# Small work in four banks at the two ends, and statistics moved by some steps

## The chip, the cores and the metric

One NeuronCore of one Trainium2 chip. The metric is the device time of one execution in microseconds, a median of several runs. One execution was also profiled.

## The reference, cut to what matters

A language-model tower of one layer over 16 sequences of 1024 tokens, with 256 channels:

```python
h = table[tokens] + bias                                  # embedding
h = h + attention(layernorm(h))                           # 16 heads of 16 channels, all 1024 keys
h = h + experts(layernorm(h))                             # 16 experts, top 2, capacity 2560 each
# attention: qkv = x @ w_qkv.T + b; softmax(q k^T / 4) v; @ w_out.T + b
# experts: sigmoid gate, top 2, weights normalised; a token's rank in its expert by a running
# count in token order; ranks over the capacity are dropped; gelu(x w1) w2; weighted sum
```

All in float32. The order of tokens decides the ranks, so the sequences are routed one after the other.

## The kernel before, in words

The kernel has two blocks. The first does embedding, attention, gate and routing, and scatters the normalised rows of every token to the slots of its two experts in DRAM. The second runs the experts over those slots and adds the results to the output rows. The change touches the first block alone.

The first block is written out by hand as *windows*, one per sequence and one more at either end: window w from -1 to 16, each of 128 *steps* t. Each engine runs through the same loop over windows and steps with its own work, and semaphores alone hold the engines together. In window w, `cur` says that sequence w has its attention now, `prv` that sequence w-1 is finished (output projection, second norm, gate, routing), `nxt` that sequence w+1 is prepared (gather, embedding, first norm, q, k and v). In window -1 only `nxt` holds, in window 16 only `prv`; these two are the head and the tail, or the ends. Everywhere else attention fills the step: TensorE makes score blocks for the maxima (L789, into three banks `s1_ps`, 42 steps ahead of use), VectorE reduces them (L646), TensorE makes the scores less the maxima (L796, three banks `s2_ps`), ScalarE takes the exponential (L518), TensorE multiplies by v (L822, bank `o_ps`).

The heads of a sequence are four *units* of four heads. q and k of a unit are projected (L713), evacuated twice by ScalarE (L465, L467), split into a high and a low part by GpSimd (L389), and copied by twelve DMAs of SyncE into stacked layouts `q_stack` and `k_stack` (L315, L317). Two further rows of each stack hold the maxima and a constant -1. The constant is written by eight memsets on VectorE at the very start (L683), two per unit.

Beside that stands *small work*, at even steps given by a table: turning the heads' outputs (L707), projecting q, k and v, turning normalised rows (L697, `x_turn`, `on_turn`, `x2_turn`), output products (L740, `out`), gate (L749, L755), ranks (L763), and turning the maxima (L726, `max_turn`, after GpSimd has split them at L375 and L377). All of it uses one PSUM bank, `m_ps`: before each piece TensorE waits until the piece before it has been taken out by ScalarE or VectorE (`taken`). Many of the table's entries are idle in windows -1 and 16, and the banks `s2_ps` too.

The next sequence's rows come by eight indirect gathers of GpSimd (L395), one per tile of 128 tokens, all on one semaphore. GpSimd then adds the bias to all eight tiles in one instruction (L399); in window -1 VectorE does it (L662). The statistics of the first norm are made by VectorE at the steps of `STAT1_AT` (L534, L537), the root by GpSimd at `LN1_AT` (L362, L364), the eight rows from there on, one a step (L368; in window -1 by VectorE, L543). The second norm works the same way from `LN2_AT` = 80; the maxima of one unit are split by GpSimd at step 87.

GpSimd's order in a window is: scatters of the sequence before, splits of q and k, gathers, the embedding sum, maxima, first norm, second norm, copies into `h2` (L406) and `base` (L412). The expert choice is on VectorE in pieces at nine steps from 100 (`choose_experts`).

Of the kernel before, what the change touches and what calls it, by code (L numbers as in the profile page):

```python
# [5 lines left out]
P = 128  # L6
F32 = mybir.dt.float32
# [4 lines left out]
ALU = mybir.AluOpType  # L12
# [48 lines left out]
STAT1_AT = (18, 19, 22, 23, 32, 33, 34, 35, 36)  # L61
LN1_AT, LN2_AT = 38, 80
# [45 lines left out]
def attention_and_routing(nc, dram, NB, CAP):  # L108
# [5 lines left out]
    with ctx:  # L114
# [82 lines left out]
        emb_in = sem("emb_in")  # L197
# [81 lines left out]

        with nc.Block() as block:  # L280

            @block.sync
            def _(sp):
# [5 lines left out]
                def window(w, flags):  # L289
                    prv, cur, nxt = flags  # L290
                    for t in range(WIN):
                        g, o = t // STEPS, t % STEPS
                        if t == 0 and nxt:

                            wait(sp, emb_in, (w + 1) * 16 * NT)
                            sp.dma_start(tok[:, :], dram["tok"][w + 1]).then_inc(tok_in, 16)
# [9 lines left out]
                        if t == QK_AT[g] + 8 and here(flags, g + 2):  # L306
                            u, gb, b = w * G + g + 2, (g + 2) % G, w + (g + 2) // G
                            if w < 0:
                                sp.wait_ge(ones_s, PAIR * G)
                            wait(sp, split_s, u * 2 + 2)  # L310
                            wait(sp, s2_s, (u - G + 1) * SC)
                            for n in range(3):
                                for r in range(PAIR):
# [3 lines left out]
                                    sp.dma_start(k_stack[gb][rows, :].bitcast(F32),  # L317
                                                 qk_part[K_TERMS[n]][HALF + frm:HALF + frm + 32, :].bitcast(F32)).then_inc(stack_in[gb], 16)
# [13 lines left out]
            def _(pool):  # L332
# [46 lines left out]
                def window(w, flags):  # L379
                    prv, cur, nxt = flags  # L380
                    for t in range(WIN):
# [8 lines left out]
                        if t in GATHER_AT and nxt:  # L390
                            n = GATHER_AT.index(t)
                            if n == 0:
# [3 lines left out]
                                                    bass.IndirectOffsetOnAxis(ap=tok[:, n:n + 1], axis=0)).then_inc(emb_in, 16)  # L396
                        if t == EMB_AT and nxt and cur:
                            wait(pool, emb_in, (w + 2) * 16 * NT)
                            pool.tensor_tensor(emb[:, :, :], emb[:, :, :], b_tok[:, :].unsqueeze(1).broadcast_to((P, NT, C)),  # L399
                                               ALU.add).then_inc(emb_b, 1)  # L400
# [6 lines left out]
                        if t == BASE_AT and nxt:  # L407
# [3 lines left out]
                            wait(pool, emb_b, w + 2)  # L411
# [5 lines left out]
                        if 0 <= t - LN1_AT < NT and nxt and cur:  # L417
                            normalise(emb, mv1, rstd1, xn, xn_s, t - LN1_AT)
# [5 lines left out]
                        if 0 <= t - LN2_AT < NT and prv and cur:  # L424
                            normalise(h2, mv2, rstd2, xn2, xn2_s, t - LN2_AT)
# [24 lines left out]
            def _(act):  # L450
                def empty_small(t, w, flags):
# [5 lines left out]
                    b_before, g_before = w + (lu - 1) // G, (lu - 1) % G  # L457
                    if name == "qk":
# [6 lines left out]
                        act.activation(qk_full[:, cols], m_ps[:, :], ACT.Identity, bias=b_qk[:, gb:gb + 1]).then_inc(qk_fulls, 1)  # L465
                        wait(act, stack_in[g_before], (b_before + 1) * 192)
                        act.activation(qk_part[0][:, cols], m_ps[:, :], ACT.Identity, bias=b_qk[:, gb:gb + 1]).then_inc(qk_out, 1)  # L467
                    elif name == "v":
# [3 lines left out]
                                       m_ps[:, 0:C].rearrange("p (n h g d) -> p g (n h) d", n=2, g=2, h=HG),  # L472
                                       ACT.Copy).then_inc(v_s, 1)
                    elif name == "max_turn":
                        act.wait_ge(max_turn, u + 1)
                        wait(act, max_in[g_before], (b_before + 1) * 16 * PAIR)
                        act.activation(max_rows[:, :], m_ps[0:2 * HG * NT, 0:P], ACT.Copy).then_inc(max_rows_s, 1)
                    elif name in ("x_turn", "on_turn", "x2_turn"):
# [8 lines left out]
                                       m_ps[:, :].rearrange("p (c n) -> p c n", c=CC), ACT.Copy).then_inc(went, 1)  # L487
                    elif name == "gate":
                        if part == 0:
                            act.wait_ge(gate_mm, b + 1)  # L490
                            wait(act, gate_turn, b)
                            act.activation(gate_t[:, :], m_ps[:, 0:2 * P], ACT.Copy).then_inc(gate_t_s, 1)
                        else:
# [3 lines left out]
                                           m_ps[:, 0:2 * P].rearrange("p (n i e) -> p i n e", n=2, i=4)[:, :, :, 0:E_], ACT.Exp,  # L497
                                           scale=-1.0).then_inc(gate_s, 1)

                def window(w, flags):  # L500
                    prv, cur, nxt = flags
                    for t in range(WIN):
# [8 lines left out]
                        empty_small(t, w, flags)  # L511
                        if cur:
# [12 lines left out]
            def _(dve):  # L525
# [20 lines left out]
                def choose_experts(b, at):  # L546
# [589 lines left out]
```

## Time and profile before

| | |
|---|---|
| median of 3 runs | 4497.93 us (4493.56 to 4517.03) |
| the profiled execution | 4478.45 us |
| its span, first to last instruction | 4476.7 us |
| TensorE busy | 4276.0 us (96%) |
| VectorE busy | 3429.2 us (77%) |
| ScalarE busy | 2985.1 us (67%) |
| GpSimd busy | 1621.7 us (36%) |
| mean granted TensorE clock | 0.973 |

Attention starts in earnest near 127 us and its last step is near 3390 us; window 16 ends near 3474 us, and the rest is the experts. A window in between takes some 199 to 210 us. In the profile PE is TensorE, DVE VectorE, ACT ScalarE, POOL GpSimd, SP SyncE; L12 is line 12 of the kernel. A matmul's end is modelled, so a busy TensorE is not one at its peak. The granted clock is 1.0 at 2.4 GHz and 0.5 at 1.2 GHz.

### The profile page before, as it was taken

The numbers are of one execution on the slowest core, as the hardware profiler recorded it, in microseconds if no ns is written. First come the engines' busy times: TensorE is split into PE (matmuls) and PEld (weight loads), VectorE is DVE, ScalarE is ACT, GpSimd is POOL, SyncE is SP. The second block draws the span as 40 slices with busy tenths as digits, with TensorE's granted clock in tenths as the row PEclk, the third lists the DMA queues.
The fourth block names the chain that finished last, engine by engine and source line by source line (L and its number), as shares of the span: only waits on it lengthen the run. The fifth ranks groups of instructions, "written<-read, shape, count | busy, mean of one in ns | idle before, by whom it ended". The sixth has DMA issues, their size and how long they took to land. (4 is left out here: it accounts for less than half of the span.)

```text
span 4476.7 us, 73795 instructions
## 1 busy us (share of the span) xinstructions
PE 4276.0 (96%) x27340; PEld 2209.4 (49%) x27340; DVE 3429.2 (77%) x6619; ACT 2985.1 (67%) x5618; POOL 1621.7 (36%) x1352
## 2 busy tenths in 40 slices
PE   5999999999999999999999999999995899999998
PEld 2334343333333333433343333333332799999997
DVE  5888888888898888888888988888872455555543
ACT  0677877777777778777777777787873344444443
POOL 2212423332423324233334233242313355555555
PEclk7899999999999999999999999999996999999999
DMA  2777423222322223222223222232210555555554
GB/s 49 164 174 160 75 40 58 39 49 42 51 39 40 41 43 57 39 40 39 39 39 53 39 40 41 44 54 42 30 25 10 109 104 107 104 101 105 106 107 68
DMA packets 223990, 291.74 MB, mean 65 GB/s; under 512 B 36880, under 2 KB 189200, under 8 KB 223632
## 3 DMA queue, kind: packets, MB, share of 16 engines
q1 hardware_dynamic: 159120, 222.86, 27.1%
q0 software_dynamic: 64512, 64.16, 10.2%
q8 instruction: 218, 3.57, 0.4%
q14 instruction: 140, 1.15, 0.1%
HBM read 77.24 MB, written 135.33 MB: 47 GB/s over the span
## 5 line engine op out<-in xcount | busy, mean ns | idle before, releaser
L646 DVE TENSOR_REDUCE half_max<-s_ps 128x1 f32<-128x512 f32 x4096 | 2595.4, 683 | 376.1 <-PE s_ps L789 369.8
L518 ACT ACTIVATE probs<-s_ps 128x512 f32<-128x512 f32 x4096 | 2216.7, 598 | 654.5 <-PE s_ps L796 627.9
L789 PE MATMUL s_ps<-k_stack,q_stack 48*128 48x512 f32 x4096 | 1548.3, 458 | 54.5 <-DVE half_max L646 38.1
L796 PE MATMUL s_ps<-q_stack,k_stack 50*128 50x512 f32 x4096 | 1537.7, 453 | 7.9 <-DMA k_stack<-qk_part 6.8
L796 PEld LDWEIGHTS s_ps<-q_stack,k_stack 50*128 50x128 f32 x4096 | 646.0, 186 | 1192.2 <-ACT probs L518 940.2
L822 PE MATMUL o_ps<-probs,v_sb 128*32 128x512 f32 (+1 forms) x8920 | 1120.3, 574 | 0.4 <-ACT probs L518 0.4
L789 PEld LDWEIGHTS s_ps<-k_stack,q_stack 48*128 48x128 f32 x4096 | 635.8, 188 | 130.5 <-DVE half_max L646 109.5
L919 POOL DMA_INDIRECT out_rows<-y,token_of x320 | 520.9, 1628 | 473.2 <-DMA out_rows<-y,token_of 201.5
L389 POOL TENSOR_TENSOR qk_part<-qk_full,qk_part 128x512 fp32r<-128x512 f32 x128 | 164.2, 1282 | 1130.8 <-ACT qk_part L467 1130.5
L964 ACT ACTIVATE hid_full<-hid_ps 128x512 f32<-128x512 f32 x320 | 191.6, 599 | 542.8 <-PE hid_ps L1039 542.8
L1051 PE MATMUL y_ps<-w,hid 128*128 128x256 f32 x3840 | 479.5, 285 | 0.0
L1051 PEld LDWEIGHTS y_ps<-w,hid 128*128 128x128 f32 x3840 | 465.3, 192 | 0.1
L1039 PE MATMUL hid_ps<-rowsT,w 128*128 128x512 f32 x1920 | 454.4, 392 | 5.0 <-DVE rowsT L986 5.0
L1008 DVE TENSOR_TENSOR hid<-hid_full,hid 128x512 fp32r<-128x512 f32 x320 | 219.0, 692 | 257.0 <-ACT hid L965 257.0
L1039 PEld LDWEIGHTS hid_ps<-rowsT,w 128*128 128x128 f32 x1920 | 358.0, 190 | 77.0 <-issue 2.9
L822 PEld LDWEIGHTS o_ps<-probs,v_sb 128*32 128x32 f32 x8920 | 176.0, 108 | 390.4 <-issue 222.8
L440 POOL DMA_INDIRECT slot_rows<-xn,slot_at x256 | 253.5, 990 | 310.3 <-DVE xn L606 204.8
L713 PE MATMUL m_ps<-xnT,wqk 128*128 128x512 f32 x512 | 295.1, 660 | 2.0 <-ACT qk_part L467 1.4
L999 DVE TENSOR_TENSOR y<-y_ps,weight_of 128x512 f32<-128x512 f32 x160 | 110.6, 691 | 202.0 <-PE y_ps L1051 189.7
L965 ACT ACTIVATE hid<-hid_ps 128x512 fp32r<-128x512 f32 x320 | 189.8, 593 | 0.0
L375 POOL CAST max_part<-row_max 128x32 fp32r<-128x32 f32 x64 | 13.7, 214 | 449.2 <-DVE row_max L652 449.2
L740 PE MATMUL m_ps<-wo,turned 128*128 128x256 f32 x512 | 152.3, 422 | 4.3 <-DVE h L630 3.6
(108 smaller groups left out, 2911.8 us busy)
## 6 DMA issues: line engine op xcount, KB each, us to landing
q_stack<-qk_part SPq DMA_DIRECT2D x384, 128.0 KB, 6.0
k_stack<-qk_part SPq DMA_DIRECT2D x384, 128.0 KB, 6.6
slot_rows<-empty SPq DMA_DIRECT2D x80, 516.0 KB, 9.0
rows<-slot_rows SPq DMA_DIRECT2D x80, 516.0 KB, 4.4
out_rows<-h SPq DMA_DIRECT2D x16, 1024.0 KB, 9.9
w_raw<-in_w SPq DMA_DIRECT2D x32, 512.0 KB, 6.2
out_rows<-y,token_of POOLq DMA_INDIRECT x320
slot_rows<-xn,slot_at POOLq DMA_INDIRECT x256
```

The costliest lines, as they stand in the source:

```text
L440: pool.indirect_dma_start(dram["slots"], bass.IndirectOffsetOnAxis(ap=slot_at[:, n, k:k + 1], axis=0), xn2[:, n, :], None, bounds_check=SL ...
L518: act.activation(probs[(t // 2) % 2][:, 2 * hp + i, :], s2_ps[:, ((w * WIN + t) * 2 + i) % RING, :], ACT.Exp, scale=HD ** -0.5).then_inc(e ...
L646: dve.tensor_reduce(half_max[u % 2][:, at, step % 2:step % 2 + 1], s1_ps[:, (u * SC + step * 2 + i) % RING, :], AX.X, ALU.max).then_inc(s1 ...
L713: last = pe.matmul(m_ps[:, :], wqk[:, c, gb, :], xnT[:, c, 512 * half:512 * half + 512], start=(c == 0), stop=(c == CC - 1))
L789: pe.matmul(s1_ps[:, block % RING, :], q_stack[gb][at:at + KQ, pair * N + n * P:pair * N + n * P + P], k_stack[gb][at:at + KQ, cols:cols + ...
L796: pe.matmul(s2_ps[:, block % RING, :], k_stack[g][at:at + KS, hp * N + mt * P:hp * N + mt * P + P], q_stack[g][at:at + KS, cols:cols + 512 ...
L822: last = pe.matmul(o_ps[32 * hh:32 * hh + 32, cols], v_sb[:, g, mt, hh, :], probs[lp % 2][:, hh, cols], start=(mt == 0), stop=(mt == NT - 1))
L919: pool.indirect_dma_start(dram["out_rows"], bass.IndirectOffsetOnAxis(ap=token_of[:, k % TE, n:n + 1], axis=0), y[k % 2][:, n, :], None, c ...
L964: act.activation(hid_full[k % 2][:, f, :], hid_ps[:, f, 0:ST], ACT.Gelu).then_inc(gelu_s, 1)
L1008: dve.tensor_tensor(hid[k % 2][LO][:, f, :], hid_full[k % 2][:, f, :], hid[k % 2][HI][:, f, :].bitcast(F32), ALU.subtract).then_inc(hid_lo, 1)
L1039: last = pe.matmul(hid_ps[:, f, 0:ST], w1[e_par][a][:, c, f * P:(f + 1) * P], rowsT[par][b][:, c, :], start=((c, a, b) == terms[0]), stop= ...
L1051: last = pe.matmul(y_ps[:, q, (n % 2) * C:(n % 2) * C + C], hid[par][a][:, f, n * P:(n + 1) * P], w2[e_par][b][:, f, :], start=((f, a, b) ...
```

## The change

- The statistics of the next sequence move from steps 18, 19, 22, 23, 32 to 36 to steps 22, 23, 32 to 38; the first norm starts at step 40 instead of 38. The rows of the second norm leave out steps 86 and 87 and end at 88 and 89.
- In windows -1 and 16 small work takes turns in four banks, `m_ps` and the three of `s2_ps`. A piece waits for the one four places before it. (The two halves of one q-and-k product count as one place.)
- Each gather has its own semaphore. In window -1 VectorE adds the bias tile by tile and makes each tile's statistics at once.
- The memsets: two at the start, six after the first norm of window -1; SyncE's copies wait for those of their unit.
- In window -1 ScalarE issues the copies into `k_stack`, SyncE those into `q_stack`.
- The expert choice is cut differently between steps 105 and 107.

```diff
-STAT1_AT = (18, 19, 22, 23, 32, 33, 34, 35, 36)
-LN1_AT, LN2_AT = 38, 80
+STAT1_AT = (22, 23, 32, 33, 34, 35, 36, 37, 38)
+LN1_AT, LN2_AT = 40, 80
+LN1_ROWS_AT, LN2_ROWS_AT = (40, 41, 42, 43, 44, 45, 46, 47), (80, 81, 82, 83, 84, 85, 88, 89)
...
-        emb_in = sem("emb_in")
+        emb_in = [sem(f"emb_in{n}") for n in range(NT)]
...
+        def numbers(w):
+            flags, k, nth = (w >= 1, 0 <= w < NB, w + 1 < NB), -1, {}
+            for t in sorted(SMALL):
+                name, lu, part = SMALL[t]
+                if here(flags, lu):
+                    k += not (name == "qk" and part % 2 == 1)
+                    nth[t] = k
+            return nth
+
+        ENDS = {w: numbers(w) for w in (-1, NB)}
+
+        def bank(w, t):
+            k = ENDS[w][t] % 4 if w in ENDS else 0
+            return m_ps[:, :] if k == 0 else s2_ps[:, k - 1, :]
...
 # SyncE
-                            wait(sp, emb_in, (w + 1) * 16 * NT)
+                            for n in range(NT):
+                                wait(sp, emb_in[n], (w + 1) * 16)
...
-                            if w < 0:
-                                sp.wait_ge(ones_s, PAIR * G)
+                            if u < G:
+                                sp.wait_ge(ones_s, PAIR * (u + 1))
...
+                                    if w >= 0:
+                                        sp.dma_start(k_stack[gb][rows, :].bitcast(F32), ...
...
 # GpSimd
-                        if 0 <= t - LN1_AT < NT and nxt and cur:
-                            normalise(emb, mv1, rstd1, xn, xn_s, t - LN1_AT)
+                        if t in LN1_ROWS_AT and nxt and cur:
+                            normalise(emb, mv1, rstd1, xn, xn_s, LN1_ROWS_AT.index(t))
...
-                        if 0 <= t - LN2_AT < NT and prv and cur:
-                            normalise(h2, mv2, rstd2, xn2, xn2_s, t - LN2_AT)
+                        if t in LN2_ROWS_AT and prv and cur:
+                            normalise(h2, mv2, rstd2, xn2, xn2_s, LN2_ROWS_AT.index(t))
...
 # ScalarE
+                        if w < 0 and t == QK_AT[g] + 8 and here(flags, g + 2):
+                            u = w * G + g + 2
+                            act.wait_ge(ones_s, PAIR * (u + 1))
+                            act.wait_ge(split_s, u * 2 + 2)
+                            for n in range(3):
+                                for r in range(PAIR):
+                                    rows, frm = slice(HALF * r + n * HD, HALF * r + (n + 1) * HD), HALF + 32 * r
+                                    act.dma_start(k_stack[u][rows, :].bitcast(F32),
+                                                  qk_part[K_TERMS[n]][frm:frm + 32, :].bitcast(F32)).then_inc(stack_in[u], 16)
...
 # VectorE
-                            dve.wait_ge(emb_in, (w + 2) * 16 * NT)
-                            dve.tensor_tensor(emb[:, :, :], emb[:, :, :], b_tok[:, :].unsqueeze(1).broadcast_to((P, NT, C)),
-                                              ALU.add).then_inc(emb_b, 1)
-                        if t in STAT1_AT and nxt:
-                            dve.wait_ge(emb_b, w + 2)
+                            for n in range(NT):
+                                dve.wait_ge(emb_in[n], 16)
+                                then(dve.tensor_tensor(emb[:, n, :], emb[:, n, :], b_tok[:, :], ALU.add), emb_b, n + 1)
+                                statistics(emb, stat1, mv1, stats1, 0, n)
+                            statistics(emb, stat1, mv1, stats1, 0, NT)
+                        if t in STAT1_AT and nxt and cur:
+                            dve.wait_ge(emb_b, (w + 2) * NT)
...
                         if not cur and nxt and t == LN1_AT:
                             normalise(emb, mv1, rstd1, xn, rstd1_s, xn_s, w + 1)
+                            for n in range(1, G):
+                                ones(n)
...
-                for g in range(G):
+                def ones(g):
                     for r in range(PAIR):
                         dve.memset(k_stack[g][HALF * r + 32:HALF * r + HALF, :].bitcast(F32), -1.0).then_inc(ones_s, 1)
+                ones(0)
...
 # VectorE, choose_experts: steps 105, 106, 107
-                        dve.tensor_scalar(gsum[:, :], gsum[:, :], 1e-6, None, ALU.add).then_inc(route, 1)
-                    elif at == 6:
-                        dve.wait_ge(route, k2 + 2)
+                        then(dve.tensor_scalar(gsum[:, :], gsum[:, :], 1e-6, None, ALU.add), route, k2 + 2)
                         then(dve.reciprocal(gsum[:, :], gsum[:, :]), route, k2 + 3)
...
-                    elif at == 7:
+                    elif at in (6, 7):
                         dve.wait_ge(route, k2 + 5)
-                        for i in range(2):
-                            dve.tensor_tensor(hot[i][:, :, :], ...
+                        dve.tensor_tensor(hot[at - 6][:, :, :], ...
...
 # TensorE; every small piece now writes bank(w, t) in place of m_ps
+                    users = {}
+                    if w == 0:
+                        for work in last_four:
+                            wait(pe, *taken(work, -1))
...
                             held = work[0] == "qk" and work[2] % 2 == 1
-                            if before is not None and not held:
+                            if w in ENDS:
+                                k = ENDS[w][t]
+                                if k >= 4 and not held:
+                                    wait(pe, *taken(users[k - 4], w))
+                                elif k == 0 and before is not None:
+                                    wait(pe, *taken(before, w))
+                                users[k] = work
+                                last_four[k % 4] = work
+                            elif not held:
                                 wait(pe, *taken(before, w))
...
-                pe.wait_ge(ones_s, PAIR * G)
```

## Rows read from the trace of the kernel before

**Rows 1.** The page's head.
```profile
span 4476.7 us, 73795 instructions
```

**Rows 2.** Waits, whole run (who <- whom: us in total, times, longest us).
```profile
DVE stat L534 <- POOL emb L399: 36.6, 14, 5.0
...
PE s_ps L789 <- DVE half_max L646: 38.1, 56, 4.0
...
PE m_ps L726 <- POOL max_part L377: 19.1, 15, 3.0
```

**Rows 3.** Timeline, window 5 (start, us, engine, line, op, tiles [idle before <-releaser]).
```profile
1173.23 4.54 POOL L399 TENSOR_TENSOR emb<-emb,b_tok 128x2048 f32<-128x2048 f32 x1 [6.33 <-DMA emb<-in_table,tok]
...
1177.80 0.43 DVE L534 BATCH_NORM_STATS2 stat<-emb 128x6 f32<-128x256 f32 x1 [3.37 <-POOL emb L399]
...
1176.00 0.49 PE L796 MATMUL s_ps<-q_stack,k_stack 50*128 50x512 f32 x1
...
1186.50 0.50 PE L796 MATMUL s_ps<-q_stack,k_stack 50*128 50x512 f32 x1
```

**Rows 4.** Timeline of TensorE, window 1, steps 20 and 24.
```profile
357.49 0.50 PE L796 MATMUL s_ps<-q_stack,k_stack 50*128 50x512 f32 x1
...
363.81 0.50 PE L796 MATMUL s_ps<-q_stack,k_stack 50*128 50x512 f32 x1
```

**Rows 5.** Timeline, window 14: first stack copy, and step 20.
```profile
3010.26 0.60 SPq L315 DMA_DIRECT2D q_stack<-qk_part  x1
...
3021.45 0.49 PE L796 MATMUL s_ps<-q_stack,k_stack 50*128 50x512 f32 x1
```

**Rows 6.** Timeline, second norm and maxima, windows 5 and 15.
```profile
1281.13 9.67 POOL L368 TENSOR_SCALAR xn<-h,mv,rstd 128x256 f32<-128x256 f32 x8
...
1288.51 0.21 DVE L652 TENSOR_REDUCE row_max<-half_max 128x32 f32<-128x64 f32 x1
...
3337.52 0.44 PE L726 MATMUL m_ps<-ident,max_part 128*128 128x128 f32 x1 [2.97 <-POOL max_part L377]
```

**Rows 7.** Windows: stretch, us, busy us by engine, granted clock, DMA share, GB/s.
```profile
3334.00:3350.00 16.00, 13.03 (x52) 4.23 (x49) 0.00 (x0) 8.28 (x17) 5.13 (x6) 0.58 0.01 3
```

**Rows 8.** Timeline of the head, before 65 us.
```profile
17.32 0.95 POOL L395 DMA_INDIRECT emb<-in_table,tok  x1 [0.30 <-issue]
...
21.67 2.28 DVE L662 TENSOR_TENSOR emb<-emb,b_tok 128x2048 f32<-128x2048 f32 x1
...
27.48 0.26 POOL L362 TENSOR_SCALAR var_sb<-mv 128x8 f32<-128x8 f32 x1 [9.21 <-DVE mv L537]
...
30.42 1.09 PE L697 MATMUL m_ps<-ident,xn 128*128 128x128 f32 x4 [9.13 <-DVE xn L543]
...
38.95 3.78 PE L713 MATMUL m_ps<-xnT,wqk 128*128 128x512 f32 x4 [0.69 <-ACT xnT L486]
...
44.09 1.99 PE L713 MATMUL m_ps<-xnT,wqk 128*128 128x512 f32 x4 [1.36 <-ACT qk_part L467]
...
47.52 1.27 POOL L389 TENSOR_TENSOR qk_part<-qk_full,qk_part 128x512 fp32r<-128x512 f32 x1 [2.04 <-ACT qk_part L467]
...
48.88 0.70 SPq L315 DMA_DIRECT2D q_stack<-qk_part  x1
...
64.14 1.22 PE L789 MATMUL s_ps<-k_stack,q_stack 48*128 48x512 f32 x3 [10.97 <-DMA k_stack<-qk_part]
```

**Rows 9.** Timeline of the tail.
```profile
3395.15 0.63 PE L697 MATMUL m_ps<-ident,o_n 128*128 128x128 f32 x4 [0.90 <-DVE o_n L626]
...
3401.17 2.07 PE L740 MATMUL m_ps<-wo,turned 128*128 128x256 f32 x4 [0.69 <-ACT turned L486]
...
3419.30 2.08 PE L740 MATMUL m_ps<-wo,turned 128*128 128x256 f32 x4 [0.52 <-DVE h L630]
...
3426.08 1.09 PE L697 MATMUL m_ps<-ident,xn 128*128 128x128 f32 x4 [4.70 <-DVE xn L543]
...
3433.35 1.94 PE L749 MATMUL m_ps<-turned,gw 128*32 128x256 f32 x16 [0.78 <-ACT turned L486]
```

More of the change, by code:

```diff
@@ L457, in empty_small @@
                     b_before, g_before = w + (lu - 1) // G, (lu - 1) % G
+                    ps = bank(w, t - 1)
                     if name == "qk":
@@ L629, in empty_small @@
                         dve.wait_ge(held_s, b + 1)
[L630 removed]
+                        dve.tensor_tensor(h2[:, part, :], ps[:, 0:C], h2[:, part, :], ALU.add).then_inc(h2_s, 1)
                     elif name == "rank":
[L632 removed]
+                        give_slots(b, 0, ps)
                 def window(w, flags):
@@ L692, in _, with turn4, do_small @@
             def _(pe):
-                def turn4(src, part, done):
+                def turn4(ps, src, part, done):
                     for c in range(CC):
                         for n in range(2):
-                            last = pe.transpose(m_ps[:, (2 * c + n) * P:(2 * c + n + 1) * P],
+                            last = pe.transpose(ps[:, (2 * c + n) * P:(2 * c + n + 1) * P],
                                                 src[:, 2 * part + n, c * P:(c + 1) * P], ident[:, :])
                     last.then_inc(done, 1)
-                def do_small(work, w):
+                def do_small(work, w, ps):
                     name, lu, part = work
@@ L706, in do_small @@
                         for n in range(4):
-                            last = pe.transpose(m_ps[:, n * P:(n + 1) * P], oT[:, part, n * P:(n + 1) * P], ident[:, :])
+                            last = pe.transpose(ps[:, n * P:(n + 1) * P], oT[:, part, n * P:(n + 1) * P], ident[:, :])
                         last.then_inc(o_turn, 1)
@@ L712, in do_small @@
                             pe.wait_ge(xT_s, b * 4 + 2 * half + 2)
-                        last = pe.matmul(m_ps[:, :], wqk[:, c, gb, :], xnT[:, c, 512 * half:512 * half + 512],
+                        last = pe.matmul(ps[:, :], wqk[:, c, gb, :], xnT[:, c, 512 * half:512 * half + 512],
                                          start=(c == 0), stop=(c == CC - 1))
@@ L739, in do_small @@
                         for c in range(CC):
-                            last = pe.matmul(m_ps[:, 0:C], turned[:, c, part * P:part * P + P], wo[:, c, :],
+                            last = pe.matmul(ps[:, 0:C], turned[:, c, part * P:part * P + P], wo[:, c, :],
                                              start=(c == 0), stop=(c == CC - 1))
@@ L828, in window @@
                             held = work[0] == "qk" and work[2] % 2 == 1
-                            if before is not None and not held:
-                                wait(pe, *taken(before, w))
-                            do_small(work, w)
-                            before = work
+                            if w in ENDS:
[7 more added lines that the diff above has]
+                            elif not held:
+                                wait(pe, *taken(before, w))
+                                before = work
+                            else:
+                                before = work
+                            do_small(work, w, bank(w, t))
+                last_four = [None] * 4
                 pe.wait_ge(consts, CONSTS)
-                pe.wait_ge(ones_s, PAIR * G)
                 pe.wait_ge(loads, 16 * LOADS)
```

60 lines of the change are left out of this document (30 added, 30 removed).

## Prediction

> **What bounds the kernel now.** Read the two totals first: the profiled execution took 4478.45 us, of which the span is 4476.7 [rows 1]; 1.75 lies around it. The three timed runs have a median of 4497.93, 19.5 above the profiled one. All sums below are differences, made against the profiled execution and then taken off the median.
>
> The second view is the list of waits [rows 2]. TensorE is the engine that carries the attention phase, so what counts is what TensorE waits for. Two entries recur once per sequence: VectorE waits for the embedding sum that GpSimd makes (14 times, 36.6 us, worst 5.0), and TensorE waits for the split maxima from GpSimd (15 times, 19.1 us). The first is a wait of VectorE, but it reaches TensorE: the score banks have three buffers, so TensorE runs on a little and then waits for VectorE's maxima, the third row of the group.
>
> The third view is the timeline at such a place. In the window that starts near 1144 us (window 5; the windows are numbered from -1) GpSimd's sum runs from 1173.23 for 4.54 us and VectorE's first statistic starts only at 1177.80, after 3.37 us of idling [rows 3]. TensorE's steps 20 to 23 run from 1176.00 to 1186.50, 10.50 us. In window 1, where no such wait stands, the same four steps take 363.81 - 357.49 = 6.32 us [rows 4]. So this wait costs TensorE 4.18 us, more than the 3.37 of VectorE, because the matmuls just after it run slower.
>
> The last view is the timeline of the two ends, before 128 us and from 3395 to 3474 us, where no scores are made and one chain of dependent small steps is the time [rows 8, 9].
>
> **The change, part by part.**
>
> *Statistics of the next sequence begin at step 22 instead of 18.* Removed: the wait for the embedding sum. Step 22 lies four steps later, 6.3 us by the undisturbed 6.32, and the longest wait was 5.0 [rows 2, 4], so it goes in all 14 windows. I read steps 20 to 23 in each of the 14 as in rows 3 against the 6.32 of rows 4: the losses run from 1.2 (window 13) to 7.3 (window 14) and sum to 41.6 us. Moved: four statistics instructions; the last two now come at steps 37 and 38. I cost them at nothing, since VectorE idles between score blocks there; if that cover were gone, two statistics of 0.44 us (below) in 15 windows would be 13 us.
>
> What is late next: the stack copies of the unit that starts at step 22. In the head, a first issue at 48.88 lets TensorE begin at 64.14, 15.26 us later [rows 8]. In window 14 the first issue is at 3010.26 and step 20 starts at 3021.45 [rows 5]; undisturbed, step 22 would start two steps of 1.58 later (6.32 / 4), at 3024.6, while the stack is ready at 3010.26 + 15.26 = 3025.5. So TensorE waits there 0.9 us, and a little in perhaps two other windows; gathers run beside these copies, which they don't in the head, so it can be more. I take 4 us back over all windows, from bounds of 0.9 and 14 (1 us in each window). Net: 37.6.
>
> *Layer-norm rows: first norm two steps later, second norm with a gap.* In the second, GpSimd makes eight rows in 9.67 us from 1281.13, while the row maxima were ready at 1288.51 + 0.21 [rows 6]; splitting them waits for all eight rows. After the change six rows (7.25 us, to 1288.4) come first, then the split, then rows 6 and 7. The 19.1 us of rows 2 go, less about 0.5 in window 15, whose wait of 2.97 us is longer than two rows take (2.42): 18.6. Behind that wait of window 15 [rows 6] the clock granted over 3334 to 3350 averages 0.58 [rows 7], so most of that stretch ran at 1.2 GHz. With only about 0.5 us of idling I expect 2.4 GHz to stay; I take 4 us, between 0 and 6. Together 22.6. Rows 6 and 7 come later by the two small instructions of the split, with several steps left before the transposes that read them. Queued behind them on GpSimd are the copies into h2 and base, which nothing waits for at once.
>
> The first norm moves by two steps, and now also stands behind one split of q and k (1.27 us [rows 8], an instruction that is there already). From the last statistic at step 38 GpSimd needs at most 2.9 for the root (27.48 to 30.42 in the head, with two rows of VectorE in it), 1.3 for the split and 2.4 for two rows, 6.6 us; the transposes come at step 46, 8 x 1.58 = 12.6 us later by rows 4. Cost nothing.
>
> *The head.* Today eight memsets and the output bias stand on VectorE ahead of the embedding sum (21.67), then eight statistics; GpSimd's root starts at 27.48 [rows 8]. After: two memsets come first, six after the norm, where VectorE has nothing to do until the scores. The last gather is issued at 17.32 + 0.95 = 18.3 and has landed by 21.67; I take 21.0. Its own tile then needs a sum (2.28 / 8 and a start, some 0.35) and its statistics (3.53 us for eight today, 0.44), with the waits between them 1.2 us in all, since the other seven tiles are done while they arrive: 22.2 against 27.48, 5.2 us earlier (bounds 4.5 and 8). Next, four transposes that today take turns with ScalarE in one bank: from 30.42 to the projection at 38.95, 8.53 us. In four banks they run back to back, 4 x 1.1 = 4.4, so 4.1 is saved. Then the projection and its split, 38.95 to 48.88: 9.93, of which the two halves are 3.78 and 1.99 (the same matmuls at the two clock levels) with ScalarE between them. With another bank the second half follows at once. Today the clock rose at the end of the first half, which ran without a gap; now the transposes run into the projection, so I take 2.3 and 1.99 plus the unchanged 2.8 behind them: 7.1, saving 2.8. Sum of the head: 12.1; with both halves at 1.2 GHz 8.9.
>
> Behind that the score blocks of the first two units run at VectorE's pace as before, so the gain is carried through.
>
> The k copies now go out from ScalarE, six per unit in the first window. On ScalarE they stand ahead of the evacuations of v, about 4 us; TensorE has banks to go on, and nobody else needs v before window 0. What is it worth that two queues issue? The nearest row is the 15.26 from first issue to first block [rows 8]: nothing at one end, half of it, 7.6 per unit, at the other. I take nothing, since the twelve copies move the same bytes. The Trainium skill, "DMA: Bandwidth & Descriptors", section "Issuing engines are not separate DMA queues", says that DMAs begun by different engines run on the same 16 DMA engines and interleave, so that a second issuer saves only issue time. By that rule the split is worth at most six issues, 4.2 us by the 0.70 of the first, and no run here shows it yet.
>
> *The tail.* Transposes of the attention output: 3395.15 to 3401.17 is 6.02 us today [rows 9]; back to back at the higher clock 4 x 0.6 = 2.4, saving 3.6. Eight output products: 3401.17 to 3419.30 + 2.08 is 20.21; each waits for VectorE to empty the one bank (0.52 idle). With four banks TensorE is the limit, since VectorE needs some 0.8 per tile (0.35 + 0.44 as in the head). At 1.2 GHz 8 x 2.08 = 16.6; at 2.4 GHz, by the ratio 1.99 / 3.78 of rows 8, 8 x 1.1 = 8.8. Today the clock falls while TensorE waits between transposes; without those gaps I expect it to stay up: 11.4. The second set of transposes, 3426.08 to 3433.35, 7.27, becomes 4 x 1.1 + 0.7 = 5.1: 2.2. Sum 17.2; with the whole tail at 1.2 GHz 7.4. Expert choice, scatter and experts are unchanged and follow earlier by the same amount.
>
> *Small things.* Eight semaphores for the gathers add eight waits on SyncE and GpSimd per window; seven are met before the last. The four new waits on TensorE at the start of window 0 are for evacuations begun several steps before. Spreading the expert choice by a step moves VectorE work without adding any: nothing, bounded by the 38.1 of rows 2, most of it counted above.
>
> Sum: 37.6 + 22.6 + 12.1 + 17.2 = 89.5. Profiled, 4478.45 - 89.5 = 4389; as a median 4497.93 - 89.5 = 4408.
>
> **The rivals.**
>
> *The ends stay at 1.2 GHz.* For: both rest on long gaps of TensorE just before. Against: the gaps inside the chains are what goes. Head 8.9, tail 7.4: 13 less, 4421. Chance 0.17.
>
> *The stack copies take the place of the embedding wait.* At step 22 TensorE stops in every window until the copies land. For: window 14, where they are late [rows 5]. Against: elsewhere they are about on time. With 1 to 2 us in each of 14 windows, 14 to 28 us are paid back instead of 4: 4425. Chance 0.13.
>
> *Two issuing queues do speed the copies.* Up to 7.6 for each of two units in the head: about 4398. Chance 0.05.
>
> *Slower.* The later rows of the first norm keep TensorE waiting at step 46 in 15 windows, about 3 us each, and the clock falls each time as in window 15 [rows 6, 7], 4 us more: 105 lost, 89.5 won, 4513. It decides from the point where two rows come over 6 us later than I reckon (12.6 - 6.6) and 3 more for the clock. Against: no instruction in that chain is new. Chance 0.03.
>
> The banks might change nothing, if the engines that empty them and not the bank paced the ends; the 0.69 and 0.52 of idling after each single step [rows 8, 9] speak against it. Then 4497.93 - 65 = 4433; chance 0.02.
>
> **How the numbers follow.** The forecast has 0.60: 4408. The range 4385 to 4440 takes in all cases but the slower one and the spread of single runs. Faster by over 0.5% (22 us, about what a measurement of this kernel can tell from no change) holds in every rival but the slower: 0.94. Within 0.5%: 0.03, if several of them come together. Slower 0.03.
>
> **What would show it.** In the changed profile the wait of VectorE's statistics for the embedding sum and that of TensorE for the split maxima are gone or under 2 us; the stack waits appear in few windows; window periods shrink by 3 to 4 us; the first score block starts near 52 us; the output products of the tail follow every 1.1 us. Wrong it would be if a new wait of TensorE stands at steps 22 or 46 in every window.

## The result and the profile after

The changed kernel takes 4384.57 us (median of 4 runs, 4381.95 to 4389.46) against 4498.93 for the kernel before (4 runs): ratio 0.974, interval 0.971 to 0.977. Timed once more on one chip with 15 runs of before it is 4383.04 against 4492.10, ratio 0.976 (0.974 to 0.978). So it is 109 to 114 us faster. The forecast was a gain of 89.5 us, 4408, in a range from 4385 to 4440: the direction and the places were right, the size was 20 to 25 us short, and the time lies just under the range.

The profiled execution after takes 4382.09 us, 96.4 less than the 4478.45 of the profiled one before. By stages, from the starts of the same matmuls in both traces, in us:

| stage | before | after | gain | forecast |
|---|---|---|---|---|
| start to window 0 | 127.01 | 112.58 | 14.4 | 12.1 |
| windows 0 to 15, steps 20 to 23 | 143.4 | 101.9 | 41.5 | 37.6 |
| the same, steps 88 to 95 | 205.4 | 182.0 | 23.4 | 22.6 |
| the same, all other steps | 2914.5 | 2913.3 | 1.2 | 0 |
| end of attention to the last gate product | 44.38 | 24.13 | 20.3 | 17.2 |
| from there to the experts' first matmul | 43.48 | 47.38 | -3.9 | 0 |
| experts | 998.6 | 999.1 | -0.5 | 0 |

The waits of the kernel after (as in [rows 2]): VectorE's statistics no longer wait for the sum, and TensorE's waits behind VectorE are a third of the 38.1 before. The wait for the stacked copies, feared at step 22, is small. (Who waits for whom: us in total, times, longest us.)

```profile
PE s_ps L833 <- DVE half_max L679: 12.7, 43, 0.5
PE s_ps L840 <- DMA k_stack<-qk_part: 10.6, 17, 1.8
```

The longest of these waits does not stand at step 22 but at step 118 of window 0, where the copies of another unit are late. It was there before too, as long; first the timeline before, then after:

```profile
309.03 0.78 PE L796 MATMUL s_ps<-q_stack,k_stack 50*128 50x512 f32 x1 [1.80 <-DMA k_stack<-qk_part]
```

```profile
294.13 0.49 PE L840 MATMUL s_ps<-q_stack,k_stack 50*128 50x512 f32 x1 [1.82 <-DMA k_stack<-qk_part]
```

Behind it the clock fell to 1.2 GHz for 10.24 us before and for 6.83 after.

The timeline of window 5 after, answering to [rows 3, 6]: the sum ends at 1146.59 and the first statistic follows only at 1150.84, so nobody waits; steps 20 to 23 take 1152.26 - 1145.93 = 6.33. Later GpSimd does six rows, idles for 0.43 us, starts the split of the maxima 0.06 us after VectorE's last maximum, and then does two rows.

```profile
1142.02 4.57 POOL L423 TENSOR_TENSOR emb<-emb,b_tok 128x2048 f32<-128x2048 f32 x1 [6.58 <-DMA emb<-in_table,tok]
...
1145.93 0.50 PE L840 MATMUL s_ps<-q_stack,k_stack 50*128 50x512 f32 x1
...
1150.84 0.42 DVE L569 BATCH_NORM_STATS2 stat<-emb 128x6 f32<-128x256 f32 x1
...
1152.26 0.50 PE L840 MATMUL s_ps<-q_stack,k_stack 50*128 50x512 f32 x1
...
1246.91 7.24 POOL L391 TENSOR_SCALAR xn<-h,mv,rstd 128x256 f32<-128x256 f32 x6
1254.30 0.21 DVE L685 TENSOR_REDUCE row_max<-half_max 128x32 f32<-128x64 f32 x1
1254.57 0.21 POOL L398 CAST max_part<-row_max 128x32 fp32r<-128x32 f32 x1 [0.43 <-DVE row_max L685]
...
1255.11 2.44 POOL L391 TENSOR_SCALAR xn<-h,mv,rstd 128x256 f32<-128x256 f32 x2
```

The head and the tail after, answering to [rows 8, 9]: the root at 21.24 instead of 27.48, sixteen transposes in one piece, the first score block at 50.14 instead of 64.14; in the tail eight output products from 3316.43 to 3323.50.

```profile
21.24 0.25 POOL L385 TENSOR_SCALAR var_sb<-mv 128x8 f32<-128x8 f32 x1 [3.06 <-DVE mv L572]
...
24.18 1.08 PE L736 MATMUL m_ps<-ident,xn 128*128 128x128 f32 x4 [14.49 <-DVE xn L578]
...
25.06 2.77 PE L736 MATMUL s_ps<-ident,xn 128*128 128x128 f32 x12
...
27.88 2.71 PE L752 MATMUL m_ps<-xnT,wqk 128*128 128x512 f32 x4
...
30.42 1.88 PE L752 MATMUL s_ps<-xnT,wqk 128*128 128x512 f32 x4
...
35.11 4.25 SPq L337 DMA_DIRECT2D q_stack<-qk_part  x6
...
50.14 1.22 PE L833 MATMUL s_ps<-k_stack,q_stack 48*128 48x512 f32 x3 [15.16 <-DMA q_stack<-qk_part]
...
3314.62 1.53 PE L736 MATMUL s_ps<-ident,o_n 128*128 128x128 f32 x12 [0.81 <-DVE o_n L659]
...
3316.43 2.76 PE L779 MATMUL s_ps<-wo,turned 128*128 128x256 f32 x12
...
3322.47 1.03 PE L779 MATMUL m_ps<-wo,turned 128*128 128x256 f32 x4
3328.19 2.79 PE L736 MATMUL s_ps<-ident,xn 128*128 128x128 f32 x12 [4.70 <-DVE xn L578]
```

Stretches after (us, busy by engine, then the granted clock as the third number from the end): window 15 around the maxima, which had 0.58 in [rows 7], and the tail's transposes and products.

```profile
3254.00:3270.00 16.00, 15.38 (x97) 6.25 (x97) 5.11 (x11) 13.88 (x28) 12.13 (x12) 1.00 0.01 4
...
3314.00:3324.00 10.00, 8.88 (x48) 7.70 (x48) 6.10 (x22) 2.07 (x4) 0.97 (x1) 1.00 0.01 2
```

### The profile page after: what moved, and what is told of

It is laid out like the page before. It is cut to its first block and busy times, and to the rows that moved or that the text cites. A ratio compares the mean times of both kernels' runs of the same rounds, so it can differ in the third digit from the quotient of the medians.

```text
span 4380.4 us, 73920 instructions
## 1 busy us (share of the span) xinstructions
PE 4235.6 (97%) x27340; PEld 2198.1 (50%) x27340; DVE 3429.6 (78%) x6626; ACT 2977.7 (68%) x5618; POOL 1623.4 (37%) x1352
## 3 DMA queue, kind: packets, MB, share of 16 engines
q14 instruction: 140, 1.15, 0.1%
## 5 line engine op out<-in xcount | busy, mean ns | idle before, releaser
L752 PE MATMUL m_ps<-xnT,wqk 128*128 128x512 f32 x500 | 284.0, 650 | 0.1
L391 POOL TENSOR_SCALAR xn<-h,mv,rstd 128x256 f32<-128x256 f32 x120 | 145.2, 1223 | 1.6
```

Source lines behind the costliest of these rows:

```text
L752: last = pe.matmul(ps[:, :], wqk[:, c, gb, :], xnT[:, c, 512 * half:512 * half + 512], start=(c == 0), stop=(c == CC - 1))
```

## The experiments

**The kernel before, once more** (no edit).

> The kernel before, unchanged, profiled once more. Open is why its four timed runs had a median of 4498.93 us while the one profiled execution took 4478.45; the changed kernel's runs lie between 4381.95 and 4389.46. Theory 1 (the wait for the embedding sum is a lottery: the gathers land at other times in each execution, and the profiled one was cheap): median 4490 to 4500, runs spread by over 15 us, and in the new profile the loss in steps 20 to 23 over the windows is larger than 41.6 us if its time is larger. Theory 2 (the clock falls after the wait for the split maxima, in window 15 or elsewhere, in some executions more often than in others): the same spread, but the difference between the two profiles lies behind step 88. Theory 3 (another chip or time, nothing to do with the kernel): spread small, and the profile's steps are all a little longer by the same ratio.

4489.27 us (12 runs, 4477.68 to 4493.13); the 22 runs of before beside it 4490.36 (4470.81 to 4501.31). The profiled execution took 4493.13, 14.7 more than the first one, and lost 59.7 us in steps 20 to 23 of windows 1 to 14 where the first lost 41.4 (here against 6.33 for four undisturbed steps; the forecast's 41.6 is against 6.32). So theory 1 had the place; but its cause was wrong, as the wait itself had not grown. The waits of this execution, beside 36.6 in [rows 2]:

```profile
DVE stat L534 <- POOL emb L399: 35.4, 14, 4.7
```

Window 9 shows what differs. The sum lies at the same distance from the window's step 18 in both executions (0.56 us before it). First the timeline of the execution of [rows 1], the sum and steps 20 and 24, and then its stretch from step 18 to step 24:

```profile
1993.05 4.58 POOL L399 TENSOR_TENSOR emb<-emb,b_tok 128x2048 f32<-128x2048 f32 x1 [6.45 <-DMA emb<-in_table,tok]
...
1997.03 0.49 PE L796 MATMUL s_ps<-q_stack,k_stack 50*128 50x512 f32 x1
...
2005.31 0.50 PE L796 MATMUL s_ps<-q_stack,k_stack 50*128 50x512 f32 x1
```

```profile
1993.61:2005.31 11.70, 10.42 (x72) 4.84 (x68) 9.10 (x21) 8.12 (x16) 4.48 (x3) 1.00 0.30 39
```

Then the same of the second execution:

```profile
2003.54 4.57 POOL L399 TENSOR_TENSOR emb<-emb,b_tok 128x2048 f32<-128x2048 f32 x1 [6.49 <-DMA emb<-in_table,tok]
...
2007.52 0.49 PE L796 MATMUL s_ps<-q_stack,k_stack 50*128 50x512 f32 x1
...
2019.56 0.79 PE L796 MATMUL s_ps<-q_stack,k_stack 50*128 50x512 f32 x1
```

```profile
2004.10:2019.56 15.46, 14.23 (x73) 6.17 (x69) 10.00 (x23) 8.12 (x16) 4.47 (x3) 0.71 0.22 28
```

The same stall, but in the second the clock fell to 1.2 GHz behind it (0.71 on average, the matmul of 0.49 taking 0.79): 12.04 us for the four steps instead of 8.28. Counted in the granted clock of the trace, it fell behind this wait in 5 of the 14 windows in the first execution (23.9 us at 1.2 GHz) and in 11 in the second (78.5 us).

**The statistics alone.**

```diff
-STAT1_AT = (18, 19, 22, 23, 32, 33, 34, 35, 36)
-LN1_AT, LN2_AT = 38, 80
+STAT1_AT = (22, 23, 32, 33, 34, 35, 36, 37, 38)
+LN1_AT, LN2_AT = 40, 80
```

> The kernel before with only the steps of the first norm's statistics and root moved (22 to 38, 40). By its own term in the profiled execution: 41.6 us shorter, about 4457 on a median of 4498. Theory 1: it takes the lottery with it, so it gains more than its term, 55 to 60 us (about 4440), and its runs lie within 10 us. Theory 2: 42 us and a spread as wide as before.

4442.26 us (5 runs, 4431.27 to 4447.37), 48.1 less than before's 4490.36; ratio 0.989 (0.987 to 0.992). More than the 41.6 of the one trace, less than theory 1's 55, and the runs lie 16 us apart, not 10. In its trace the loss at steps 20 to 23 is 1.6 us, and the clock falls behind none of these steps. It still falls at step 89 in four windows (5, 8, 10 and 15), behind the wait for the maxima, which this kernel keeps.

**The gap in the second norm's rows alone.**

```diff
+LN2_ROWS_AT = (80, 81, 82, 83, 84, 85, 88, 89)
...
-if 0 <= t - LN2_AT < NT and prv and cur:
-    normalise(h2, mv2, rstd2, xn2, xn2_s, t - LN2_AT)
+if t in LN2_ROWS_AT and prv and cur:
+    normalise(h2, mv2, rstd2, xn2, xn2_s, LN2_ROWS_AT.index(t))
```

> The kernel before with only the gap in the second norm's rows (steps 86 and 87 left out). By its own term: 23.5 us shorter, about 4475. Theory 1: 23 us and a spread over 15 us. Theory 2: 35 to 40 us (about 4460) and a spread under 10 us.

4467.34 us (11 runs, 4450.90 to 4479.30), 23.0 less; ratio 0.995 (0.994 to 0.997). The term is right, and the spread of 28 us stays, as theory 1 said: it does not come from here. Steps 88 to 95 take 11.5 us in windows 1 to 14 instead of 12.5, and 10.73 in window 15 instead of 18.14.

The profiled execution, 4450.90, is the fastest of the eleven, and its tail shows one reason. From the last score matmul to the last gate product it takes 36.2 us, as in the kernel with both moves below, against 44.2 to 45.1 in the seven other traces with one bank at the ends. The clock fell 25 us behind the last score matmul in these two traces and 6 to 9 us behind it in the seven. The output products with one bank take 1.13 here at 2.4 GHz, with the same idling as the 2.07 and 2.08 of [rows 9]:

```profile
3380.46 1.13 PE L741 MATMUL m_ps<-wo,turned 128*128 128x256 f32 x4 [0.69 <-ACT turned L487]
3382.11 1.13 PE L741 MATMUL m_ps<-wo,turned 128*128 128x256 f32 x4 [0.52 <-DVE h L631]
```

**Both moves inside the windows.** The two edits above together.

> The kernel before with both moves inside the windows (statistics at step 22, gap in the second norm's rows) and the ends as they were. Alone they gave 48.1 and 23.0 us on medians. If the clock's falls behind the two waits are separate: 71 us together, about 4420 beside 4491, runs within 10 us, no stretch at 1.2 GHz between step 0 of window 1 and step 127 of window 15. If a fall behind one wait also carried the other's price (or a fall saved at one place is suffered at the other, as the four falls at step 89 in the kernel with the statistics alone may be read): 75 us or more.

4422.00 us (4410.89 to 4427.81) beside 4492.03, 70 less: the two add up. The runs lie 17 us apart, not 10 as expected. No clock fall is left behind the two waits, but one stands in window 14, where steps 20 to 23 took 11.67 us. There GpSimd idled between two gathers, the split and the copies came late, and TensorE waited for them (timeline of this kernel; the releaser in the second row is inferred, and the same gap in before is put down to issue):

```profile
2949.06 1.02 POOL L396 DMA_INDIRECT emb<-in_table,tok  x1 [0.30 <-issue]
2953.45 0.97 POOL L396 DMA_INDIRECT emb<-in_table,tok  x1 [3.37 <-ACT qk_part L468]
...
2977.20 0.79 PE L797 MATMUL s_ps<-q_stack,k_stack 50*128 50x512 f32 x1 [2.52 <-DMA k_stack<-qk_part]
```

That is the late stack of the forecast [rows 5], and it does come, with a fall of the clock behind it: 5.3 us instead of 0.9.

**The statistics two steps earlier than before.**

```diff
-STAT1_AT = (18, 19, 22, 23, 32, 33, 34, 35, 36)
+STAT1_AT = (16, 17, 22, 23, 32, 33, 34, 35, 36)
```

> The kernel before with the first two statistics of the next sequence at steps 16 and 17 in place of 18 and 19, some 2.2 us earlier, so that VectorE's wait for the embedding sum is that much longer in every window, the sum itself being where it was. Three executions of before have lost 42 to 61 us behind this wait, of which some 32 are the stall and the rest stretches at 1.2 GHz, in 5 to 12 of 14 windows. If the stall alone counts: 14 x 2.2 + 1.4 in window 1 = 32 us slower than before, about 4523. If a longer stall makes the clock fall in every window: 3 to 4 us more in each of the windows where it held, another 10 to 30, so 4535 to 4555, and runs closer together than those of before (22 to 30 us apart), because no window is left to chance.

4553.89 us (4539.34 to 4567.88) beside 4492.03: 61.9 slower, ratio 1.012 (1.010 to 1.015). VectorE's wait itself grew by 44.5 (81.1 below against the 36.6 of [rows 2]) and not by 32, and the time by more than that. The clock now falls behind the wait in all of windows 1 to 14 (133.1 us at 1.2 GHz). The total was as expected, with more of it in the wait itself; that the runs would come closer together was not: they lie 28 us apart, since each fall lasts from 3.4 to 17 us. Of this kernel's waits:

```profile
DVE stat L534 <- POOL emb L399: 81.1, 15, 8.3
```

**The changed kernel with one bank at the ends.**

```diff
-ENDS = {w: numbers(w) for w in (-1, NB)}
+ENDS = {}
...
```

> The changed kernel with small work at the two ends back in one bank; all else stays. By the trace of after the four banks give 4.9 (first transposes) and 2.7 (q and k) in the head and 20.2 in the tail, of which 3.9 were lost again behind it: 24 to 28 us slower than after, 4409 to 4412. If the banks were worth nothing (the engines that empty them set the pace): 4385. Either theory of the spread expects its runs as close together as those of the changed kernel.

4412.37 us (4408.50 to 4421.24) beside the 4384.57 and 4383.04 of the changed kernel: the banks are worth 28 to 29 us, at the upper end of the 24 to 28 expected. In its trace the first score block starts at 59.14, 9.0 later than with four banks, and the output products stand again at 2.08 with 0.52 of idling between them:

```profile
3340.35 2.07 PE L779 MATMUL m_ps<-wo,turned 128*128 128x256 f32 x4 [0.69 <-ACT turned L511]
3342.94 2.08 PE L779 MATMUL m_ps<-wo,turned 128*128 128x256 f32 x4 [0.52 <-DVE h L663]
```

**The changed kernel with one sum in the head**, all memsets at the start.

```diff
 for n in range(NT):
     dve.wait_ge(emb_in[n], 16)
-    then(dve.tensor_tensor(emb[:, n, :], emb[:, n, :], b_tok[:, :], ALU.add), emb_b, n + 1)
-    statistics(emb, stat1, mv1, stats1, 0, n)
+dve.tensor_tensor(emb[:, :, :], emb[:, :, :], ...).then_inc(emb_b, NT)
+dve.wait_ge(emb_b, NT)
+for n in range(NT):
+    statistics(emb, stat1, mv1, stats1, 0, n)
...
```

> The changed kernel with the head's embedding sum as one instruction over all eight tiles after the last gather, the eight statistics behind it, and all eight memsets at the start again. In the trace of after GpSimd's root starts at 21.24 us instead of 27.48, 6.2 earlier. If the head is a chain up to the first score block: 6 us slower than after, root near 27.5. If the stack copies or the scores hide it: no change.

4390.04 us (4381.86 to 4392.95), 7.0 over the changed kernel timed beside it (4383.04, 4379.34 to 4390.73); the runs of the two overlap, so the trace decides. The root comes 6.2 later than after, and the first block 6.2 later than the 49.38 of the changed kernel profiled beside it, so the head is one chain:

```profile
27.48 0.25 POOL L385 TENSOR_SCALAR var_sb<-mv 128x8 f32<-128x8 f32 x1 [9.14 <-DVE mv L572]
...
55.59 1.22 PE L835 MATMUL s_ps<-k_stack,q_stack 48*128 48x512 f32 x3 [15.12 <-DMA q_stack<-qk_part]
```

**The changed kernel with SyncE issuing all copies of the head.**

```diff
-if w >= 0:
+if True:
     sp.dma_start(k_stack[gb][rows, :].bitcast(F32), ...
...
-if w < 0 and t == QK_AT[g] + 8 and here(flags, g + 2):
+if False and t == QK_AT[g] + 8 and here(flags, g + 2):
```

> The changed kernel with SyncE issuing the copies into k_stack in window -1 as well, in turn with those into q_stack, and none from ScalarE. From first copy to first score block it took 15.26 us before and 15.04 after. Theory (the bytes set the time): 15.0 to 15.3, and no difference in time. Rival (two issuing queues bring the copies in earlier): up to 3.5 us later for each of two units, the issues of one queue being 7.5 us instead of 4.1.

4383.91 us (4377.25 to 4391.03) beside 4383.04: no difference. First copy to first block is 15.26 us here and 15.03 after:

```profile
34.56 0.69 SPq L337 DMA_DIRECT2D q_stack<-qk_part  x1
...
49.82 1.22 PE L833 MATMUL s_ps<-k_stack,q_stack 48*128 48x512 f32 x3 [15.39 <-DMA k_stack<-qk_part]
```

The issues of one queue span 7.7 us and those of two 4.3, and yet the last copy lands only 0.2 us sooner after the first issue. With one queue the issues follow each other every 0.64 us and the landings every 1.07, so not the issuing but the moving of the bytes sets the time. What the forecast cites of the Trainium skill ("DMA: Bandwidth & Descriptors", "Issuing engines are not separate DMA queues") agrees, with these 0.2 us.

**The kernel before with eight gather semaphores.**

```diff
-emb_in = sem("emb_in")
+emb_in = [sem(f"emb_in{n}") for n in range(8)]
...
```

> The kernel before with one semaphore for each of the eight gathers and nothing else. In the changed kernel GpSimd's DRAIN at the end of the first block takes 8.48 us instead of 4.64, and TensorE waits 39.2 us there instead of 35.4. In the four kernels profiled so far with one semaphore for all gathers it takes 4.643 each time, in the two with eight 8.482. Theory: the drain grows with the number of semaphores on which GpSimd's DMAs are counted: 8.48 here. Rival: something else of the changed kernel (the shorter tail before it) makes it longer: 4.64 here. The eight waits on SyncE and GpSimd in each window themselves: no effect on either theory, so 4490 to 4498.

4489.78 us (10 runs) beside 4492.10: no difference that can be measured. But the drain takes 8.48 in this trace: the next block's first instruction on GpSimd starts after 10.12 us of idling, where the execution of [rows 1] has 6.26 and the changed kernel 10.11.

```profile
3484.77 0.20 POOL L909 MEMSET x_ident<- 128x128 f32 x1 [10.12 <-POOLq L280]
```

So the semaphores cost the 3.8 us that the tail lost again.

**The changed kernel with one semaphore for two gathers.**

```diff
-.then_inc(emb_in[n], 16)
+.then_inc(emb_in[n // 2], 16)
...
```

> The changed kernel with one semaphore for two gathers, four in all. If GpSimd's drain at the end of the block grows by an equal amount with each semaphore (8.482 - 4.643 over seven of them = 0.55 us each): 4.643 + 3 x 0.55 = 6.29 there. In the head each pair's first tile waits for its second: the root at 21.3 to 22.5 instead of 21.24. Together 1 to 2 us faster than after, 4382, which the medians can't tell; the trace can. Rival (the drain has two levels): 8.48 or 4.64.

4381.35 us (4379.38 to 4388.30), like the changed kernel. The theory of equal amounts fell: with four semaphores the drain still takes 8.40, nearly as with eight, and the head's root comes at 22.39, 1.15 later. What the drain works on stays open.

**Both moves and eight semaphores.** The edits of the two kernels together.

> Both moves inside the windows and eight gather semaphores, the ends as before. In the kernel with the two moves and one semaphore, TensorE lost 5.34 us at steps 20 to 23 of window 14: GpSimd idled 3.37 us between the first two gathers (3.18 and 3.00 in two executions of before, at the same gather), the split of k came late, so did the stack copies, and TensorE waited for them. In no kernel with eight semaphores does that gap stand. Theory (the added wait instructions shift GpSimd's program, and with it the place where it loads code): no gap over 0.4 us there, window 14 back to 201.1 us, steps 20 to 23 at 6.33. Against that the drain at the end of the block at 8.48 in place of 4.64: the total within 3 us of 4422. Rival (the gap hangs on when window 14 comes, that is on the faster ends): the gap of some 3.2 us and the loss of 1 to 5 us stay.

4412.14 us (4409.06 to 4422.85) beside 4484.34, 72 less. GpSimd's gap is gone, and steps 20 to 23 of window 14 take 6.33:

```profile
2945.30 1.02 POOL L397 DMA_INDIRECT emb<-in_table,tok  x1 [0.30 <-issue]
2946.62 0.97 POOL L397 DMA_INDIRECT emb<-in_table,tok  x1 [0.30 <-issue]
```

So the gap went as the theory expected and not as the rival did: the added semaphores, not the faster ends, take the late stack away. The total was expected within 3 us of the 4422 of the two moves and came 9.9 below it; 7.7 of that is the difference between the runs of before timed beside each (4484.34 and 4492.03).

**The changed kernel, once more** (no edit).

> The changed kernel once more, timed beside the kernel before on one chip. The first four runs of before had a median of 4498.93 us, the 22 of the second series 4490.36. If the gain is the sum of the parts measured alone (23.0 for the gap, 48.1 for the statistics, 28 for the banks, some 5 for the sum tile by tile, 3.8 lost at the end of the block): 100 us, so 4390 beside 4490. If the first comparison stands as it is (4384.57 against 4498.93): 114 us. Its runs should lie within 10 us, since no wait is left behind which the clock falls.

4383.04 beside 4492.10, 109.1: between the two expectations. The parts alone give 72 for the windows with eight semaphores, 28 for the banks and 6 to 7 for the sum tile by tile, 106 to 107; the rest is within the spread of medians. The runs lie 11 us apart, not within 10, those of before 18 to 31 in each series.

## Why the prediction was wrong

The step that failed is the last one of the sum: differences of one profiled execution, taken off the median. The forecast saw that this execution was 19.5 us faster than the median, and said nothing of why. The 67 runs of before timed for the experiments (4470.81 to 4502.31) show it: their time and their mean granted clock go together (correlation -0.95), with 4476.8 us on average at 0.973 and 4495.1 at 0.968.

The executions of before differ in how often the clock falls. Where traces are at hand, most of that is behind the wait for the embedding sum: 41.4, 59.7, 51.0 and 47.0 us lost at steps 20 to 23 in four kernels that share it (before twice, eight semaphores, the gap alone), with 23.9, 78.5, 68.3 and 44.4 us at 1.2 GHz. The stall alone is some 34 of it, by estimate: there a straight line through these four pairs meets no time at 1.2 GHz. The change takes the wait away, and with it the falls: a typical execution gains more than the lucky one that was profiled. Not all of the difference between runs lies there: the runs of the kernel with both moves, without that wait, still lie 17 us apart, and the tail with one bank takes 36.2 or some 44 us.

Of the 24.9 us that were missing, 18.0 are this difference between medians and the profiled pair (114.4 against 96.4). Of these, 5.3 come from the first median of before, 4498.93 of four runs, which lies 7 to 15 us above the medians of the longer series (4484.34 to 4492.10): beside 15 runs the gain is 109.1. The head of the profiled execution before was a lucky one too, its first block at 64.14 against 65.5 to 66.0 in seven others with the same head.

The other 6.9 us are terms of the sum:

- *Statistics*: 41.5 instead of 37.6. The 41.6 of the forecast are the losses of windows 2 to 14; window 1, counted among the 14, has none. The wait went in all windows as forecast, and the four statistics moved cost nothing. The 4 us for late stacks were not paid. With the two moves alone 5.3 were paid in window 14; the eight semaphores, costed at nothing, took away the gap in GpSimd's program that made the copies late.
- *Maxima*: 23.4 against 22.6, and the clock stays at 1.00 in window 15, as forecast.
- *Head*: 14.4 against 12.1. The root came 6.2 us earlier (5.2 forecast), the transposes took 3.7 instead of 4.4, q and k 7.2 (7.1 forecast), the two queues gave 0.2 (0 forecast).
- *Tail*: 20.3 against 17.2: eight products took 0.88 each and not 1.1, which is 1.7, and the two sets of transposes saved 0.6 more each. Of this, 3.9 was lost again in GpSimd's drain, which the forecast did not see: it costed the semaphores' waits, and not their end.

The rivals: the ends did not stay at 1.2 GHz, by the granted clock of 1.00 in the tail's products; with one bank at the ends, two traces of nine had the products at 2.4 GHz too (1.13 above), so the gaps of one bank do not bring the clock down each time. The stack copies do not take the place of the wait, by 0.6 us of loss left at steps 20 to 23. Two queues do not speed the copies, by the 0.2 us. The later rows of the first norm keep nobody waiting. That the banks change nothing is refuted by the 28 us. The range ended at the 4398 of the fastest rival less the spread of single runs (its full price, twice 7.6 off 4408, would be 4393), and had no case for a profiled execution that is itself out of the ordinary.

## What to carry to other kernels

Where a profiled execution is faster than the median, ask what the others lose, and look at the runs' granted clocks: a wait of the bottleneck engine costs its length plus the clock that falls behind it, and the second part differs from run to run. Price a removed wait by the two together, from more than one trace where there is one. Taking turns in one bank costs where the engines work in one chain, 28 to 29 us at the ends here; what it costs inside the windows was not measured.

## What was not expected of the hardware

- The same stall of some 2 us left the clock at 2.4 GHz in one execution and brought it to 1.2 GHz in another, at the same step of the same window, for 10 us (window 9 above). What decides was not found. With the wait for the sum lengthened by two steps it fell in every window that has the wait.
- The wait at step 118 of window 0 is the same in all 14 traces, 1.80 to 1.85 us; the clock fell behind it in nine of them, for 3.4 to 27.3 us, and not in the other five, and steps 113 to 127 took 21.9 to 30.5 us, against 20.7 to 21.0 in window 1. The changed kernel keeps this part of the difference between runs.
- A longer end for GpSimd's DMAs: its drain at the end of the block takes 4.64 us with one gather semaphore, 8.40 with four and 8.48 with eight, in every trace of each kind.
- In all six traced executions with one gather semaphore GpSimd idles 3.0 to 3.6 us before the same gather (window 14, second of eight), and in none with more. In the execution of [rows 1] the gather's 3.18 us of idling end at 3002.99, and a transfer of an instruction queue starts at 3001.90; in all six one starts 0.9 to 1.5 us before that gather. That the gap is code loading is argued from this, not shown: in the kernel with one sum in the head such a transfer starts 0.10 before the gather, without a gap.
- In the head the view of the granted clock reads 1.00 from the start, but the trace of the changed kernel has no record of the clock before 29.40 us, and the first one is a rise to 1.0. Before it four transposes take 0.92 us, as at 1.2 GHz in the tail (2.77 and 2.79 for twelve): there the matmuls' own times are the witness.
